# Convolution with recurrent attention on one core: both planes of the end terms split into rounded part and remainder

## The edit

The odd end term is split like the even one: ScalarE rounds both planes in one instruction and writes the negated copy of both in a second; the adding transfer covers both planes; the end weights in memory grow from 9 to 12 blocks of 128x128, all of them split; and TensorE multiplies 18 float32r products, the six with term remainders last. `DEPTH`, the number of end-term buffers, goes from 3 to 2, and their reuse waits on the adding transfer in place of the convolution's end. The history has 35 rows in place of 36. For tasks of image 0 above layer 2 the `seed` of the task before is issued one slot earlier. An unused path (`negate`, `add_neighbours`; `direct` was true for every task) is gone, and the preparation of the weights writes the split end weights through a new buffer `sides`.

```diff
-HIST = 36
-SCRATCH_ROWS = 9
+HIST = 35
+SCRATCH_ROWS = 10
 LOCKSTEP = 28
-DEPTH = 3
+DEPTH = 2
 X_RING = 2
 FIRST_ROUND_IN = 0
 SCRATCH_FREE = FIRST_ROUND_IN + 3 * (L - 1) + 2
 QUAD = 4
-FIRST_ADDED = L
...
-        end_weight = [sb(f"end_weight{b}", [128, 9, 128]) for b in range(W_RING)]
-        end_weights = nc.dram_tensor("end_weights", (L, 128, 9 * 128), f32, kind="Internal").ap()
+        end_weight = [sb(f"end_weight{b}", [128, 12, 128]) for b in range(W_RING)]
+        end_weights = nc.dram_tensor("end_weights", (L, 128, 12 * 128), f32, kind="Internal").ap()
...
-        end_hi = [sb(f"end_hi{b}", [128, PLANE], f32r) for b in range(2)]
-        end_lo = [sb(f"end_lo{b}", [128, PLANE], f32r) for b in range(2)]
+        end_hi = [sb(f"end_hi{b}", [128, 2, PLANE], f32r) for b in range(2)]
+        end_lo = [sb(f"end_lo{b}", [128, 2, PLANE], f32r) for b in range(2)]
...
-                sp.dma_start(end_weights[l], staged[:, l % 2, 3:12].rearrange("p k o -> p (k o)")).then_inc(
+                sp.dma_start(end_weights[l], staged[:, l % 2].rearrange("p k o -> p (k o)")).then_inc(
...
-            def product(t, m, bank, fresh=False, rows=(1, 0, 2)):
+            def product(t, m, bank, fresh=False, rows=(1, 0, 2), parts=(0, 1, 2)):
+
 
                 l = t.layer
                 if m < 2:
-                    hi, lo = mid_hi[t.n % 2], mid_lo[t.n % 2]
-                    pairs = ((w_hi[l], hi), (w_lo[l], hi), (w_hi[l], lo))
-                elif m == 3:
-                    w, hi, lo = end_weight[t.n % W_RING][:, :, :].bitcast(f32r), end_hi[t.n % 2], end_lo[t.n % 2]
-                    pairs = ((w[:, 3:6], hi), (w[:, 6:9], hi), (w[:, 3:6], lo))
+                    hi, lo = mid_hi[t.n % 2][:, m], mid_lo[t.n % 2][:, m]
+                    pairs = ((w_hi[l][:, 3 * m:3 * m + 3], hi), (w_lo[l][:, 3 * m:3 * m + 3], hi),
+                             (w_hi[l][:, 3 * m:3 * m + 3], lo))
+                    order = [(row, k) for row in rows for k in parts]
                 else:
-                    pairs = ((end_weight[t.n % W_RING], end_terms[t.n % DEPTH]),)
-                parts = [(row, k) for row in rows for k in range(len(pairs))]
-                for row, k in sorted(parts, key=lambda p: p[1]) if m == 3 else parts:
+                    w, at = end_weight[t.n % W_RING][:, :, :].bitcast(f32r), 9 - 3 * m
+                    hi, lo = end_hi[t.n % 2][:, m - 2], end_lo[t.n % 2][:, m - 2]
+                    pairs = ((w[:, at:at + 3], hi), (w[:, 6 + at:9 + at], hi), (w[:, at:at + 3], lo))
+                    order = [(row, k) for k in parts for row in rows]
+                for row, k in order:
                     w, terms = pairs[k]
-                    if m == 3 and k == 2 and row == rows[0]:
-                        pe.wait_ge(end_rested, 16 * (t.number + 1))
                     o0, o1 = max(0, 1 - row), H - max(0, row - 1)
                     mm = nc.tensor.matmul(
-                        bank[:, o0 * HALF:o1 * HALF], w[:, (3 * m if m < 2 else 0) + row, :],
-                        (terms if m == 3 else terms[:, m % 2])[:, (o0 + row - 1) * HALF:(o1 + row - 1) * HALF],
-                        start=fresh and row == 1 and k == 0, stop=row == 2 and k == len(pairs) - 1,
+                        bank[:, o0 * HALF:o1 * HALF], w[:, row, :],
+                        terms[:, (o0 + row - 1) * HALF:(o1 + row - 1) * HALF],
+                        start=fresh and row == 1 and k == 0, stop=row == 2 and k == 2,
                         skip_group_check=True)
                 return mm
...
-            def odd_end(t):
-                some(pe, end_formed, direct_till(t))
-                pe.wait_ge(edges_formed, t.number + 1)
+            def ends(t):
+
+                pe.wait_ge(end_rounded, t.number + 1)
+                pe.wait_ge(w_streamed[t.n % W_RING], 16 * sum(u.n % W_RING == t.n % W_RING for u in TASKS[:t.number + 1]))
                 pe.wait_ge(seeded, t.number + 1)
-                pe.wait_ge(w_streamed[t.n % W_RING], 16 * sum(u.n % W_RING == t.n % W_RING for u in TASKS[:t.number + 1]))
-                product(t, 2, diff_bank(t))
-
-            def even_end(t):
-                pe.wait_ge(end_rounded, t.number + 1)
-                product(t, 3, sum_bank(t)).then_inc(conv_done, 1)
+                product(t, 2, diff_bank(t), parts=(0, 1))
+                product(t, 3, sum_bank(t), parts=(0, 1))
+                pe.wait_ge(end_rested, 16 * (t.number + 1))
+                product(t, 2, diff_bank(t), parts=(2,))
+                product(t, 3, sum_bank(t), parts=(2,)).then_inc(conv_done, 1)
...
-                    odd_end(prev)
-                    even_end(prev)
+                    ends(prev)
...
             def form_edges(t):
 
-                some(act, conv_done, done_by(t.n - DEPTH))
+                some(act, end_rested, 16 * done_by(t.n - DEPTH))
...
             def round_end(t):
 
                 some(act, conv_done, done_by(t.n - 2))
-                some(act, end_formed, direct_till(t))
+                act.wait_ge(end_formed, t.number + 1)
                 act.wait_ge(edges_formed, t.number + 1)
-                terms = end_terms[t.n % DEPTH][:, 1, :]
-                nc.scalar.activation(end_hi[t.n % 2][:, :], terms, ACT.Copy)
-                nc.scalar.activation(end_lo[t.n % 2][:, :], terms, ACT.Copy, scale=-1.0).then_inc(end_rounded, 1)
-
-            def terms_of_ends(cur, near):
-                if near is not None and not near.direct:
-                    negate(near)
-                if cur is not None:
-                    round_end(cur)
+                terms = end_terms[t.n % DEPTH][:, :, :]
+                nc.scalar.activation(end_hi[t.n % 2][:, :, :], terms, ACT.Copy)
+                nc.scalar.activation(end_lo[t.n % 2][:, :, :], terms, ACT.Copy, scale=-1.0).then_inc(end_rounded, 1)
...
             def form_end(t):
-                some(dve, conv_done, done_by(t.n - DEPTH))
+                some(dve, end_rested, 16 * done_by(t.n - DEPTH))
...
+            def seeds_before(slot):
+
+                t = AT.get(slot)
+                return t is not None and t.late and t.layer > 2 and AT.get(slot - 1) is not None
+
             def step(slot):
                 prev, near, coming = AT.get(slot - 1), AT.get(slot + 1), AT.get(slot + 2)
                 behind, behind3 = follower(slot, 2), follower(slot, 3)
                 lead4 = leader(slot, 4)
                 attends = behind is not None and behind.layer > 0
-                if prev is not None:
+                if prev is not None and not seeds_before(slot):
...
                     seed(prev)
...
-                if near is not None and near.direct:
+                if near is not None:
                     form_end(near)
+                if seeds_before(slot + 1):
+                    seed(AT[slot])
...
-            def add_neighbours(t):
-
-                pool.wait_ge(end_negated, added_till(t))
-                some(pool, end_summed, 16 * added_till(t) - 16)
-                nc.gpsimd.dma_start(
-                    view(end_terms[t.n % DEPTH][:, :, :], 0, [[PLANE + 1, 2], [1, PLANE - 1]]),
-                    view(history(t.older), 1, [[PLANE - 1, 2], [1, PLANE - 1]]),
-                    accum_op=ALU.add).then_inc(end_summed, 16)
-
             def add_end(t):
 
                 pool.wait_ge(end_rounded, t.number + 1)
                 some(pool, end_rested, 16 * t.number)
-                nc.gpsimd.dma_start(end_lo[t.n % 2][:, :], end_terms[t.n % DEPTH][:, 1, :],
+                nc.gpsimd.dma_start(end_lo[t.n % 2][:, :, :], end_terms[t.n % DEPTH][:, :, :],
                                     accum_op=ALU.add).then_inc(end_rested, 16)
...
```

More of the change, by code:

```diff
@@ L104, in __init__ @@
         self.late = self.leads and layer > 0
-        self.direct = self.late or layer < FIRST_ADDED
         self.number = self.attending = self.links = self.head = self.row = None
@@ L158, in give_heads @@
         busy[t.n + 1] += 0.57
-        busy[t.n - 1] += 0.91 if t.direct else 0.0
+        busy[t.n - 1] += 0.91
         busy[t.n - (1 if t.late else 2)] += 1.1
@@ L260, in conv_seq_kernel @@
         for name, size in (("identity", 128), ("middle", 256), ("halves", 512), ("outer", 128),
-                           ("half_middle", 128), ("conv_b", 128), ("w1", 128), ("w2", GATES * 2 * R), ("staged", 2 * 12 * 128),
+                           ("half_middle", 128), ("conv_b", 128), ("w1", 128), ("w2", GATES * 2 * R), ("staged", 2 * 12 * 128), ("sides", 3 * 2 * 128),
                            ("w_raw", 2 * C * TAPS)):
@@ L269, in conv_seq_kernel @@
         staged = pieces["staged"].rearrange("p (b k o) -> p b k o", b=2, k=12)
+        sides = pieces["sides"].rearrange("p (b s o) -> p b s o", b=3, s=2)
         conv_bias_raw = pieces["conv_b"][0:L, :]
@@ L302, in conv_seq_kernel @@
         taken = sb("taken", [128, 2, JOINT])
-        summed = sb("summed", [128, 2, JOINT])
         cell = sb("cell", [128, JOINT])
@@ L336, in conv_seq_kernel @@
```

(44 more changed lines are left out.)

## The computation

```python
for idx in range(L):                      # L = 8, C = 128
    x = relu(conv3x3_same(x, conv_w[idx]) + conv_b[idx])
    nh, nc = _dsu(x.mean((-2, -1)), ht[0], ct[0], p)
    if idx != 0:
        kh, _ = _dsu(k, nh[0], nc[0], p);                  k = k * kh
        vh, _ = _dsu(v.mean((-2, -1)), nh[0], nc[0], p);   v = v * vh[..., None, None]
    # attention: q = x.mean, w = softmax(k.q / sqrt(C)), xo = x + sum_t w_t v_t
    x, k, v = _attention(x, k, v)
```

## Baseline

| what | before |
|---|---|
| median of 3 runs | 2029.38 us (2026.76 to 2032.64) |
| profiled execution, its own time | 2026.66 us |
| its span | 2024.9 us |
| TensorE matmuls (PE) busy | 1915.6 us, 95% |
| VectorE (DVE) busy | 1705.5 us, 84% |
| ScalarE (ACT) busy | 1174.3 us, 58% |
| GpSimd (POOL) busy | 974.2 us, 48% |
| chain of waits that ended last | PE 75%, DVE 17%, issue 4%, ACT 2% |
| transfers issued by GpSimd (adding) | 256 of 196 KB, 15.2% of the DMA engines, 3.0 us to landing |
| transfers issued by SyncE (end weights most of them) | 256 of 576 KB for the end weights, all together 29.1%, 3.7 us to landing |

### Profiler output for the unedited kernel

One profiled execution on the slowest core, in us unless ns is written; L12 is line 12 of the kernel. 1 busy time (PEld: TensorE's weight loads), 2 busy tenths in 40 slices (PEclk: granted clock), 3 DMA queues, 4 the chain that ended last, 5 costly groups with the idle time before them and its releaser, 6 DMA issues.

```text
span 2024.9 us, 33489 instructions
## 1 busy us (share of the span) xinstructions
PE 1915.6 (95%) x9947; PEld 1654.6 (82%) x9947; DVE 1705.5 (84%) x3155; ACT 1174.3 (58%) x3523; POOL 974.2 (48%) x1554
## 2 busy tenths in 40 slices
PE   8998988789999999999999999999999999999985
PEld 7787776778888878888888888888888888888864
DVE  5566678798788898889988888988888887899999
ACT  5565544455656555655666666666666656566553
POOL 3453453435454545544545555455545554555442
PEclk9999999899999999999999999999999999999998
DMA  6553332345454544444444444544445454444432
GB/s 195 153 141 103 95 79 81 81 106 135 115 129 108 132 107 114 128 130 109 126 118 126 127 127 128 135 126 120 117 127 129 127 134 119 110 118 111 102 91 75
DMA packets 86436, 239.81 MB, mean 118 GB/s; under 512 B 10410, under 2 KB 43252, under 8 KB 86260
## 3 DMA queue, kind: packets, MB, share of 16 engines
q1 hardware_dynamic: 49396, 186.28, 29.1%
q0 software_dynamic: 36864, 51.40, 15.2%
HBM read 168.70 MB, written 17.56 MB: 92 GB/s over the span
## 4 chain that ended last, share of the span: by engine, by line
PE 75%; DVE 17%; issue 4%; ACT 2%; POOL 1%; DMA 1%; ACTq 0%; DVEq 0%; SPq 0%; POOLq 0%
PE banks L589 71%; DVE hist_all L1088 7%; DVE banks L1088 3%; PE banks L695 2%; DVE end_terms L1048 1%; PE banks L640 1%; DVE mid_terms L1041 1%; DVE banks L1021 1%; DVE mid_terms L1042 1%; PE banks L683 1%; DVE factors L1071 1%; DMA x_in<-in_x 1%; ACT joint_hidden L823 0%; PE banks L667 0%; POOL mid_lo L1220 0%
## 5 line engine op out<-in xcount | busy, mean ns | idle before, releaser
L1220 POOL TENSOR_TENSOR mid_lo<-mid_terms,mid_hi 128x392 fp32r<-128x392 f32 x512 | 543.3, 1077 | 341.2 <-DVE factors L1071 238.5
L589 PE MATMUL banks<-mid_hi,w_hi 128*128 128x378 f32 (+1 forms) x1536 | 554.0, 361 | 46.1 <-DVE hist_all L1088 34.5
L589 PE MATMUL banks<-end_terms,end_weight 128*128 128x378 f32 (+1 forms) x1536 | 560.2, 502 | 23.1 <-DVE banks L1021 22.7
L1242 POOL DMA_DIRECT2D end_lo<-end_terms x256 | 228.1, 891 | 621.3 <-ACT end_lo L895 613.2
L589 PE MATMUL banks<-mid_lo,w_hi 128*128 128x378 f32 (+1 forms) x1536 | 522.3, 340 | 0.0
L589 PE MATMUL banks<-mid_hi,w_lo 128*128 128x378 f32 (+1 forms) x1536 | 521.9, 340 | 0.0
L589 PEld LDWEIGHTS banks<-end_terms,end_weight 128*128 128x128 f32 x1536 | 289.5, 195 | 170.0 <-issue 38.4
L913 ACT ACTIVATE banks<-banks,conv_bias 128x784 f32<-128x784 f32 x217 | 192.6, 887 | 379.8 <-PE banks L589 379.8
L1088 DVE SCALAR_TENSOR_TENSOR hist_all<-hist_all,factors 128x784 f32<-128x784 f32 x371 | 394.4, 1063 | 3.5
L589 PE MATMUL banks<-end_hi,end_weight 128*128 128x378 f32 (+1 forms) x1536 | 387.6, 387 | 0.0
L589 PEld LDWEIGHTS banks<-mid_hi,w_hi 128*128 128x128 f32 x1536 | 293.4, 191 | 60.8 <-DVE hist_all L1088 44.1
(11 more groups left out here) (97 smaller groups left out, 2030.1 us busy)
## 6 DMA issues: line engine op xcount, KB each, us to landing
end_weight<-end_weights SPq DMA_DIRECT2D x256, 576.0 KB, 3.7
end_lo<-end_terms POOLq DMA_DIRECT2D x256, 196.0 KB, 3.0
x_in<-in_x SPq DMA_DIRECT2D x32, 392.0 KB, 3.7
out<-hist_all SPq DMA_DIRECT2D x32, 392.0 KB, 5.0
hist_all<-in_L_conv_conv_w SPq DMA_DIRECT2D x8, 576.0 KB, 4.1
end_weights<-hist_all SPq DMA_DIRECT2D x8, 576.0 KB, 3.1
hist_all<-in_L_conv_ih_w SPq DMA_DIRECT2D x1, 48.0 KB
hist_all<-in_L_conv_hh_w SPq DMA_DIRECT2D x1, 48.0 KB
```

The lines of the kernel that those rows point to most:

```text
L589: mm = nc.tensor.matmul(bank[:, o0 * HALF:o1 * HALF], w[:, (3 * m if m < 2 else 0) + row, :], (terms if m == 3 else terms[:, m % 2])[:, (o ...
L1220: nc.gpsimd.tensor_tensor(mid_lo[t.n % 2][:, m, :], mid_terms[t.n % 2][:, m, :], mid_hi[t.n % 2][:, m, :].bitcast(f32), ALU.subtract).then ...
L1242: nc.gpsimd.dma_start(end_lo[t.n % 2][:, :], end_terms[t.n % DEPTH][:, 1, :], accum_op=ALU.add).then_inc(end_rested, 16)
```

## Measured

The edit hardly moved the run time (-0.32%).

| | before | after |
|---|---|---|
| median, us | 2028.55 (2025.86 to 2032.64, 11 runs) | 2023.51 (2014.86 to 2027.83, 11 runs) |
| ratio | | 0.9968, 95% interval 0.9956 to 0.9981 |
| profiled execution's span, us | 2024.9 | 2022.4 |
| PE / DVE / ACT / POOL busy, us | 1915.6 / 1705.5 / 1174.3 / 974.2 | 1847.1 / 1755.4 / 1333.2 / 970.4 |
| chain of waits | PE 75%, DVE 17% | PE 51%, DVE 30%, issue 7%, ACT 6%, POOL 5% |

The account below looks back on a forecast made before the run. TensorE was taken to bound the kernel from about 500 to 1900 us; of at most 105 us from cheaper products, about 65 us would remain after VectorE's limit and the early and late stretches, giving 1965 us, range 1930 to 2005.

Parts of the forecast that it names:

- 18 such products take 3.16 us: 0.41 us less a slot: TensorE's end terms: 18 float32r products take 3.16 us against 3.57 before, at most 105 us over 256 slots.
- Of the 105 us 40 were taken off: Whole kernel: 25 to 30 us off for attention-heavy slots becoming VectorE's; 10 to 15 us gained before 500 us, nothing at the end.
- What is added lies mostly beside the path: ScalarE's two copies: 0.65 us more a slot, against 1.8 us in which it waits for TensorE before each relu.
- most of a slot to land in: Adding transfers, doubled in bytes: the DMA share goes from 0.48 to about 0.7, with most of a slot to land in.
- cost a few us at most: History of one row less and earlier seeds: together expected to cost a few us at most.
- The strongest way to slower: Doubled adding transfers land late behind longer ScalarE prologue; TensorE waits some 0.6 us a slot, about 2075 us; slower had 0.08.

## Afterwards

### Why the prediction was wrong: the copies stand ahead of results that TensorE waits for

The main cause: the rounding and negating copies of ScalarE, grown from 0.53 and 0.52 us to 0.86 and 0.84 us a slot, stand in ScalarE's order ahead of two results that others wait for: the exponential, which VectorE's attention needs before it releases TensorE's next task, and the joint cell, the step for four tasks whose result `state` GpSimd hands to TensorE's score product. With the order of the tasks held as before (36 history rows), the kernel takes 2014.0 us with copies of both planes (whole copies) and 1979.5 us with copies of one plane (one-plane copies): 34.5 us of the 49 that the cheaper products had gained. With the changed order it is 2023.5 against 1991.0 us, 32.5 us. Of the 34.5 us 25 to 28 are left when runs of like granted clock (0.973 to 0.975) are compared, and an estimated 28 by the slots at full clock. That the copies cost this is shown by taking them away; that it is their place in the order is read from the waits, since no run moved them behind the exponential.

Below, the steady slot is the mean of the 64 slots between tasks 144 and 208, where the granted clock is 1.00 in every kernel. Point by point:

- "18 such products take 3.16 us: 0.41 us less a slot", from 3.57 us for both end terms. The one slot that the trace after shows agrees: 3.15 us. But both figures are of one slot; the means over the steady slots are 3.52 and 3.18 us, so the products give 0.34 us a slot, 87 us over 256 slots, and not 105.
- Of the 105 us 40 were taken off: 25 to 30 because VectorE, with 6.38 us of work a slot, comes next, and the rest for the early and late stretches. The direction was right and the size too small. With TensorE's part alone put into the kernel before, it took 1979.7 us, 49 us less and not 65; its steady slot gained 0.18 us of the 0.34, and TensorE waited 35.2 us for VectorE's attention steps between 500 and 1900 us where it had waited 12.1. The miss lies in the middle: from task 60 (560 us into the kernel before) to the last, this gave 30 us where 50 to 55 had been left from 500 us on, and ahead of it 17 us where 10 to 15 had been expected. VectorE's work differs from slot to slot: three slots in a row of the kernel before, from 1200.36 us on, held 3.3, 6.0 and 6.8 us of it, so the mean of 6.38 us says too little.
- "What is added lies mostly beside the path": 0.65 us more of ScalarE a slot, set against 1.8 us in which it waits for TensorE before each relu. This is the step that failed. The idle time is real (1.4 us a slot is left after), but it lies at the end of ScalarE's slot, ahead of the relu, and the new work at its start, ahead of the exponential and the joint cell. Here idle time that comes after those results did not pay for work ahead of them. VectorE's wait for the exponential between 500 and 1900 us rose from 9.6 to 40.6 us, and TensorE's wait for `state` from 1.0 to 15.3 us. With the order of before, TensorE's share of this came almost all by `state`: whole copies against one-plane copies raised that wait from 3.9 to 16.4 us, and the wait for VectorE's attention steps from 34.5 to 36.3. GpSimd issues the adding transfer, for which it needs the copies, before it begins the joint cell. How much each of the two ways costs by itself was not measured.
- The doubled adding transfers have "most of a slot to land in". Right: they land in 4.0 us where they took 3.0, TensorE waits 0.5 us for them in the whole execution, VectorE 0.5 us between 500 and 1900 us, and the kernel with the order of before and one-plane copies, which has all the new transfers, buffers and seeds, took what TensorE's part alone takes (1979.5 and 1979.7 us).
- The one row less and the earlier seeds would "cost a few us at most". The row cost about 10 us: 2014.0 us with 36 rows, 2023.5 with 35; with one-plane copies 1979.5 and 1991.0 us. (The kernels with 36 rows also leave out three of VectorE's subtractions in the preparation and share one small buffer, which was not priced.) In the profiled executions it lies in the steady slots: 8.1 us over 64 of them, and 8.9 us with one-plane copies. The row less adds an idle slot and moves the repeating order of layers by one slot against the groups of four slots that share a joint cell. ScalarE's copies for a group, 1.7 us, then fall just ahead of the exponential of a layer-7 task, where VectorE idles 1.67 us; and between 500 and 1900 us 86 of VectorE's sums of the middle terms take over 0.7 us, beside GpSimd's subtractions, where 48 do with 36 rows. How the 10 us split between these was not measured, and the seeds were not tried by themselves.
- The strongest way to slower, late adding transfers, didn't occur. Its other half did, the longer work on ScalarE, through the exponential and the joint cell and not through late landings.

The sum that the runs give: -49.4 (TensorE's part) + 34.5 (ScalarE's copies) + 9.5 (order with 35 rows) = -5.4 us, against 5.0 us measured. That it closes proves nothing, as each step leads from one kernel to the next; left out is only the step of 0.2 us from TensorE's part alone to the kernel with one-plane copies and 36 rows, where transfers, buffers and seeds would show. The steady slot tells it without the clock, and there the order weighs as much as the copies: 7.16 us before, 6.98 with TensorE's part alone, 6.99 with 36 rows and one-plane copies, 7.10 with whole copies, 7.22 with 35 rows. Against the 65 us forecast, 16 are missing because the cheaper products were worth less, 34.5 for the copies and 9.5 for the row.

### What to carry to other kernels

Before new work is put on an engine with idle time, look at where in its order the idle time lies and which result the new work is ahead of: in this kernel 0.65 us a slot ahead of an exponential and a joint cell cost 34.5 us, with 1.4 us a slot idle behind them. When the gain is on the engine that bounds, price it by that part alone against the next engine slot by slot, since the mean of the next engine's busy time hides its heavy slots. Here the number of history rows also drives the order of the tasks, and one row less cost about 10 us: print the order with the new number, and see which tasks the periodic work now lands on.

### What the runs showed of the hardware

VectorE's add or subtract of two tensors in SBUF was held up beside GpSimd's subtraction of two such tensors: the sum that takes 0.56 us alone took 2.63 us when it began 0.10 us after two of GpSimd's, which ended at 1201.03 us, and the sum at 1201.46. It goes the other way too: a subtraction of GpSimd's, 1.03 us alone, took 1.80 us from 1196.33 us on, beside an attention step and a difference of neighbours on VectorE, both with their tensors in SBUF. With GpSimd's subtractions cut to 16 columns no sum on that line took over 0.66 us, the attention steps that read and write SBUF fell from a mean of 1078 to 1033 ns, and the kernel became 48 us faster, GpSimd's shorter chain included. Instructions of VectorE with one operand in PSUM didn't move (1037 ns and 1037 ns for the steps into the banks). The Trainium skill's GPSIMD Engine Reference, Specifications, says that GpSimd's SBUF interfaces are shared with VectorE and contended by VectorE instructions with two SBUF inputs; the trace agrees, with 2.63 against 0.56 us.

Splitting a float32 product of 378 or 392 columns into three float32r ones gains little. By the means over the steady slots, at a granted clock of 1.00, eighteen float32r products take 3.18 us, so nine take 1.59, and the three float32 products that nine of them replaced took 3.52 - 1.59 = 1.93 us (an estimate).
